# Inverse norms of a local attention: a power on Pool replaced by a logarithm and an exponential on ACT and a Newton step on Pool

## Time and profile before

| what | value |
|---|---|
| median of 3 runs | 2102.64 us (2098.29 to 2105.67) |
| the profiled execution, its own time | 2102.57 us |
| its span in the trace | 2100.7 us |
| mean granted TensorE clock | 0.936 |
| busy: PE / DVE / ACT / POOL | 86% / 73% / 62% / 44% |
| the 64 powers on Pool (`rqk`) | 208.1 us, 3251 ns each, first at 1225.4 us, last at 1947.5 us |
| 1300 to 1500 us, busy PE / DVE / ACT / POOL | 90% / 86% / 71% / 90% |

### The profile page before, as it was taken

One profiled execution on the slowest core, in us unless ns is written; L12 is line 12 of the kernel. 1 busy time (PEld: TensorE's weight loads), 2 busy tenths in 40 slices (PEclk: granted clock), 3 DMA queues, 4 the chain that ended last, 5 costly groups with the idle time before them and its releaser, 6 DMA issues.

```text
span 2100.7 us, 43580 instructions
## 1 busy us (share of the span) xinstructions
PE 1803.0 (86%) x13432; PEld 954.8 (45%) x13432; DVE 1529.7 (73%) x2895; ACT 1302.1 (62%) x3248; POOL 916.2 (44%) x903
## 2 busy tenths in 40 slices
PE   5899999999999997779948869999879599899793
PEld 2122222222222226678825536666556366666561
DVE  3888888887889945545558558888846388888466
ACT  2587787877878884345536557777733577776431
POOL 3422000000000003777566368998801388899212
PEclk8899999999999997799969989999989799999897
DMA  4444332322233213222120211111100011111000
GB/s 113 99 99 107 65 65 68 73 55 57 61 69 71 51 32 113 74 73 75 57 65 24 90 23 27 30 26 29 31 1 0 10 32 25 30 30 26 11 0 40
DMA packets 116281, 106.54 MB, mean 51 GB/s; under 512 B 19552, under 2 KB 89312, under 8 KB 115616
## 3 DMA queue, kind: packets, MB, share of 16 engines
q1 hardware_dynamic: 111520, 95.12, 19.8%
q0 software_dynamic: 4608, 9.48, 1.3%
HBM read 43.63 MB, written 44.01 MB: 42 GB/s over the span
## 4 chain that ended last, share of the span: by engine, by line
PE 52%; POOL 15%; DVE 12%; issue 10%; ACT 8%; DMA 1%; SPq 1%; DVEq 0%; POOLq 0%; ACTq 0%
PE PS L1287 11%; PE PS L1300 10%; PE PS L1261 6%; POOL rqk L885 4%; POOL qkr L891 4%; DVE mx L1647 3%; PE PS L1609 3%; PE PS L1423 3%; POOL qkr L897 2%; POOL xbuf L801 2%; ACT pbuf L1151 2%; PE PS L1617 2%; PE PS L1431 2%; PE PS L1468 2%; PE PS L1544 2%
## 5 line engine op out<-in xcount | busy, mean ns | idle before, releaser
L1647 DVE TENSOR_REDUCE mx<-PS 128x2 f32<-128x1024 f32 x512 | 603.2, 1221 | 109.7 <-PE PS L1261 107.7
L946 ACT ACTIVATE probs<-PS 128x512 f32<-128x512 f32 x1024 | 550.5, 597 | 166.2 <-PE PS L1287 161.3
L1287 PE MATMUL PS<-qst,kst 75*128 75x512 bf16 (+1 forms) x1024 | 315.6, 389 | 17.2 <-issue 10.9
L729 POOL CAST mparts<-mneg 128x16 bf16<-128x16 f32 x32 | 6.3, 196 | 642.7 <-DVE mneg L1651 642.7
L1300 PE MATMUL PS<-probs,vaug 128*32 128x512 f32 x2048 | 275.3, 610 | 0.1
L1151 ACT ACTIVATE pbuf<-PS,nb 128x128 f32<-128x128 f32 x512 | 183.1, 388 | 66.6 <-DVE nb L1949 66.6
L885 POOL TENSOR_TENSOR rqk<-rin,neghalf 128x16 f32<-128x16 f32 x64 | 208.1, 3251 | 5.3
L1521 PE MATMUL PS<-wl,hs 128*128 128x512 f32 x384 | 188.5, 628 | 9.0 <-DVE prod L1937 5.0
L1261 PE MATMUL PS<-kst,qst 64*128 64x512 bf16 x1024 | 167.3, 393 | 24.9 <-DMA kst<-parts_dram 9.5
L1287 PEld LDWEIGHTS PS<-qst,kst 75*128 75x128 bf16 (+1 forms) x1024 | 66.9, 98 | 263.2 <-ACT probs L946 226.5
L897 POOL TENSOR_TENSOR qkr<-qkr,rqk 128x512 f32<-128x512 f32 x128 | 156.2, 1240 | 11.4 <-POOL qkr L891 11.4
(11 more groups left out here) (253 smaller groups left out, 3365.6 us busy)
## 6 DMA issues: line engine op xcount, KB each, us to landing
xbuf<-zeros SPq DMA_DIRECT2D x48, 516.0 KB, 7.6
veven<-vodd SPq DMA_DIRECT2D x129, 128.0 KB, 2.3
qst<-parts_dram SPq DMA_DIRECT2D x288, 32.0 KB
kst<-parts_dram SPq DMA_DIRECT2D x288, 32.0 KB
xt<-xbuf SPq DMA_DIRECT2D x80, 64.5 KB, 1.8
parts_dram<-parts SPq DMA_DIRECT2D x6, 768.0 KB, 5.1
wpk<-in_moe_w SPq DMA_DIRECT2D x16, 256.0 KB, 4.7
yg<-ybuf SPq DMA_DIRECT2D x16, 256.0 KB, 3.2
```

Of the source, the lines that this page charges most:

```text
L946: act.activation(probs[:, s % 2, h, :], PS[:, score_bank(u, s, h), :], ACT.Exp).then_inc(exp_done, 1)
L1287: pe.matmul(PS[:, score_bank(u, s, h), :], kst[rows, u, h, kt * P:(kt + 1) * P], qst[rows, u, h, 512 * half:512 * half + 512], start=True, ...
L1647: dve.tensor_reduce(mx[:, half, k % 2, h:h + 2, k % 8 // 2], PS[:, bank:bank + 2, :], AX.X, ALU.max, negate=True).then_inc(ring_used, 1)
```

```diff
+        lnr = sb("lnr", [P, 2, H2], at=la)
+        r0 = sb("r0", [P, 2, H2], at=la)
+        fix = sb("fix", [P, 2, H2], at=la)
...
@@ Pool, step of one tile
                         pool.wait_ge(ssq_ready, n + 1)
                         ch.settle()
                         ch.link(pool.tensor_scalar(rin[:], ssq[:, u, :, :], 1e-24, None, ALU.max))
-                        ch.link(pool.tensor_tensor(rqk[:].rearrange("p a h -> p (a h)"),
-                                                   rin[:].rearrange("p a h -> p (a h)"),
-                                                   neghalf[:, 0:1].broadcast_to([P, 2 * H2]), ALU.pow))
+                        pool.nop().then_inc(root_steps, 1)
+                        pool.wait_ge(root_steps, 3 * n + 3)
+                        ch.settle()
+
+                        ch.link(pool.tensor_tensor(fix[:], rin[:], r0[:], ALU.mult))
+                        ch.link(pool.tensor_tensor(fix[:], fix[:], r0[:], ALU.mult))
+                        ch.settle()
+                        ch.link(pool.tensor_scalar(fix[:], fix[:], -0.5, 1.5, ALU.mult, ALU.add))
+                        ch.link(pool.tensor_tensor(rqk[:], r0[:], fix[:], ALU.mult))
...
-                tile_steps(pool, step, ch, 3)
+                tile_steps(pool, step, ch, 6)
...
@@ ACT, step of one tile
                     if output:
                         act.wait_ge(max_ready, 2 * m + 2)
                         exps(0, u)
+                    if proj:
+                        act.wait_ge(root_steps, 3 * n + 1)
+                        act.activation(lnr[:], rin[:], ACT.Ln).then_inc(root_steps, 1)
+                        act.wait_ge(root_steps, 3 * n + 2)
+                        act.activation(r0[:], lnr[:], ACT.Exp, scale=-0.5).then_inc(root_steps, 1)
                     if scores:
 
                         act.wait_ge(qkT_done, j + 1)
...
                 keep_tile(0, 0)
+                act.preload_act_table_set("natural_log_exp_and_others")
                 tile_steps(act, step)
```

More of the change, by code:

```diff
@@ L354, in network_kernel @@
             sems("late_loaded yl_ready var3_ready rstd3_ready xl_ready xlT_done h_ready kept")
-        (late_filled, hs_ready, qp_done, kp_done, vp_done, sq_ready, ssq_ready, parts_ready) = \
-            sems("late_filled hs_ready qp_done kp_done vp_done sq_ready ssq_ready parts_ready")
+        (late_filled, hs_ready, qp_done, kp_done, vp_done, sq_ready, ssq_ready, parts_ready, root_steps) = \
+            sems("late_filled hs_ready qp_done kp_done vp_done sq_ready ssq_ready parts_ready root_steps")
         (qk_summed, q_scaled, k_scaled, qkT_done, qkT_kept, v_kept, sc_done, max_ready, wexp_done) = \
```

## The result

With the change the kernel takes 2122.17 us (median of 5 runs; 2115.73 to 2126.65) against 2102.64 us before (median of 5): ratio 1.009, 95% interval 1.0069 to 1.011. It is slower by about 19.5 us. The profiled execution's span is 2121.3 us against 2100.7 us.

What follows compares the result with a forecast made beforehand. The prediction took ACT's loop, grown from 8.9 to about 9.8 us, to set the step: 0.5 to 0.6 us more than 9.3, over some 62 full steps 30 to 37 us, giving 2136 us, range 2114 to 2158 us.

Steps and rivals of the forecast that it cites:

- Pool's chain set the end before: In the 64 steps, Pool's chain sets the step at about 9.3 us; ACT's own loop is only some 0.4 us behind.
- ACT's loop overtakes this chain: In each step, ACT's loop grows from 8.9 to about 9.8 us and sets the step, 0.5 to 0.6 us over 9.3.
- little of Pool's relief gets past the sum: At Pool's sum, which needs DVE's products: of some 1.3 us won on the inverse norm, at most about 0.5 us counts.
- ACT's delay of the copy: Before ACT's copy of qkT: clamp's signal and two instructions put it at about 1384.2 us, 1.0 us late.
- the 8.9 us that the forecast used: ACT's own loop without the wait for transposes, from 1383.20 to 1392.05 us, closes in about 8.9 us.
- The small instruction that served as a bound: For ACT's logarithm and exponential ahead of the copy: at most 0.30 us each.
- The signal from Pool to ACT: Between clamp and logarithm: clamp ends at 1383.40 us; with the signal the logarithm starts near 1383.6 us.
- The strongest way to the other side: ACT doesn't wait, its pair takes under 0.3 us; Pool's relief remains, 0.25 us a step, about 2086 us; chance of faster 0.1.

## Why the change made the kernel slower, and where the prediction of that was off

The main cause: ACT waits for Pool's clamp and then runs a logarithm and an exponential ahead of its copy of the transposed q and k, inside a loop of ACT's that had only about 0.5 us a step to spare. With Pool's power put back in full, and ACT's two instructions and their wait left where they stood, the kernel took 2123.95 us, as slow as with the change (2122.17 us); with the two instructions moved behind the copy and all else as in the change, it took 2090.1 us, 0.6% faster than before.

How the terms add up: the loop is ACT's copy, PE's transposes and scores, DVE's maxima, ACT's exponentials and squares, DVE's sums, Pool's clamp, and now ACT's two instructions. Its length can be read at the place where the copy's turn comes, behind the read-out of the sum of ACT's last softmax exponential (`ACTIVATION_READ_ACCUMULATOR`). All times are from start to start. The first two rows are of the kernel before, the others of the changed one:

```profile
1420.22 0.27 ACT L1151 ACTIVATION_READ_ACCUMULATOR pbuf<-PS,nb 128x1 f32 x1
1420.38 1.03 ACT L1169 ACTIVATE qkT<-PS 128x1024 f32<-128x1024 f32 x1
...
1399.15 0.27 ACT L1160 ACTIVATION_READ_ACCUMULATOR pbuf<-PS,nb 128x1 f32 x1
...
1400.17 1.00 ACT L1183 ACTIVATE qkT<-PS 128x1024 f32<-128x1024 f32 x1
```

From the copy to the next such read-out it is 8.58 us before (1383.20 to 1391.78 us) and 8.57 us after (1390.58 to 1399.15 us). From the read-out to the copy it is 1.02 us in the changed kernel, which makes the 9.59 us of three steps of four. In the kernel before, the soonest that the copy came in a full step was 0.16 us behind the read-out, which makes 8.74 us; with the second copy in each fourth step, 0.35 us, that is 8.83 us in the mean. This is an estimate, as no run shows ACT's loop with Pool's chain out of the way. A step took 9.34 us, because the copy waited for Pool's longer chain, so ACT's loop had about 0.5 us to spare. The change puts 0.86 us into it (1.02 less 0.16 us): the first 0.5 us cost nothing, and the rest, 0.34 us over some 60 steps, is the 20 us.

The two parts can be seen one at a time, with Pool's power kept. The two instructions on a constant, with nothing to wait for, put the copy 0.53 us behind the read-out, 0.37 us more than 0.16, and the kernel took 2108.15 us (0.18% over the kernel before). The wait without the two instructions put it 0.65 us behind, 0.49 us more, and the kernel took 2110.1 us (0.27%). Each about fits into the spare time; both, 0.86 us, do not.

Step by step:

- That Pool's chain set the end before, with ACT's own loop about 0.4 us behind, was right: 9.34 us against the estimate of 8.83 us, about 0.5 us. The two are not quite separate loops, though. In the chain that ended last before, one turn with one power in it takes two steps (18.53 us, from the clamp at 1383.15 us to that at 1401.68 us), and the rest of it is ACT's copy, PE, DVE and ACT's exponentials and squares. That ACT's loop overtakes this chain was right, and it carried the forecast: the trace after has PE waiting about 1.4 us for the copy in a step, and Pool idle.
- That little of Pool's relief gets past the sum, because DVE's products come last, was right: the inverse norms came about 1.5 us sooner after the clamp (2.2 us against 3.7 us), and Pool then waited 1.29 us for the products. Its sum started 3.5 us after the clamp's start (1379.94 to 1383.43 us) where it had been 3.9 us (1383.15 to 1387.05 us), so 0.4 us got past it; at most about 0.5 us had been forecast. With ACT's two instructions moved behind the copy, the relief came through: 0.19 us a step, 13 us in all.
- The term that was mis-sized is ACT's delay of the copy. It was counted from a copy that started 0.37 us after the read-out of the last exponential (1382.83 to 1383.20 us), and put at 1.0 us and a loop of 9.8 us. The copy started 1.02 us after that read-out, so it came 0.65 us later, and the loop took 9.59 us, 9.68 us with the fourth steps. That ACT could start that copy only at 1383.20 us was a loose reading too: by the program the copy also waits for PE's transposes, and these ended only at 1383.17 us (1382.51 + 0.66), so the loop without waits is shorter than the 8.9 us that the forecast used. The small instruction that served as a bound (a copy of 128x128) took 0.30 us; logarithm and exponential of 128x16 took 0.22 us each, and the copy started 0.37 us after the logarithm. The signal from Pool to ACT took 0.08 us (clamp's end 1380.18, logarithm's start 1380.26), not 0.2 us. So the cost came out at 0.34 us a step instead of 0.5 to 0.6, and the time at 2122 us instead of 2136 us, inside the range.
- The strongest way to the other side, that Pool's relief remains once ACT neither waits nor loses 0.3 us, didn't happen as the change stands. Where the wait and the two instructions no longer hold up the copy, the relief does remain: it was put at 0.25 us a step and 2086 us, and the kernel with the two instructions behind the copy gained 0.19 us a step and took 2090.1 us.

On the price of the logarithm and the exponential, the page "ScalarE: Activation LUTs" of the Trainium skill (section "What ACT_TABLE_LOAD costs") gives an instruction of N elements with constant scale and bias 186 ns + 0.833 N ns, and lets neighbours overlap by about 93 ns; for N = 16 that makes 199 ns, an estimate from that page. The trace has 216 ns, and the copy starts 0.12 us after the exponential's start, which fits the overlap. The same page (section "Table sets: the hidden batching unit") says that logarithm and exponential stand together in one set, so that going from one to the other needs no new load. The trace agrees: ACT has 20 table loads of 1283 ns before and 20 after, so reloading is no part of the 19.5 us.

## What to carry to other kernels

Work taken from the engine whose chain sets the step is worth only what lies between that chain and the next loop; before moving it, find that second loop, and see whether the engine that receives the work runs in it. On an engine that runs in order, a wait for another engine's fresh result holds up everything behind it: put the new instructions behind the next one that others wait for, into a gap where the engine would be idle anyway. Here the same change made the kernel 0.9% slower with its two new instructions ahead of one copy, and 0.6% faster with them behind it.

## What the hardware showed

A power of 128x16 elements on Pool took 3.25 us in the mean, and one of 128x4 about 1.04 us, while a product of 128x16, or a multiplication and an addition in one instruction, took 0.20 to 0.22 us: there the operation, and not the size alone, sets the price. On ACT two small instructions cost less than their own durations where nothing held them up: on a constant they took 0.28 and 0.22 us, but could start while the accumulator before them was still read out, and put the copy about 0.37 us later. Behind the wait for Pool's clamp, wait and instructions together put it about 0.86 us later.
